# Carry rows of a block group moved into the mask tile by four DMAs instead of one

## The edit

The one DMA of a group becomes one for every four blocks (four DMAs, or two for a group of 8), each with a semaphore of its own. The first of them holds the four blocks that are counted first. TensorE waits ahead of every fourth block for the piece that holds it. The data moved, their place and the order of TensorE's work stay as they were.

```diff
+    PIECE = 4
+    PIECES = G // PIECE
...
-        carry_in = [sem(f"carry_in{i}") for i in range(2)]
+        carry_in = [[sem(f"carry_in{i}_{n}") for n in range(PIECES)] for i in range(2)]
...
             def move_carries(number, b, size):
 
                 pool.wait_ge(carries_copied, number + 1)
-                first = b % SLOTS
-                pool.dma_start(masks[0:1, first:first + size, :].rearrange("a s (c r) -> a (s c) r", c=CHAINS),
-                               carries_sb[number % 2][CHAINS * (G - size):CHAINS * G, :])\
-                    .then_inc(carry_in[number % 2], 16)
+                for n in range(size // PIECE):
+                    end = b % SLOTS + size - n * PIECE
+                    rows = CHAINS * (G - (n + 1) * PIECE)
+                    pool.dma_start(masks[0:1, end - PIECE:end, :].rearrange("a s (c r) -> a (s c) r", c=CHAINS),
+                                   carries_sb[number % 2][rows:rows + CHAINS * PIECE, :])\
+                        .then_inc(carry_in[number % 2][n], 16)
...
             def count_block(carried_in, i, last):
                 for g, (b, size) in enumerate(groups_of(last)):
-                    if i == b:
-                        pe.wait_ge(carry_in[g % 2], carried_in + (g // 2 + 1) * 16)
+                    if b <= i < b + size and (i - b) % PIECE == 0:
+                        piece = (i - b) // PIECE
+                        fewer = sum(1 for _, in_g in groups_of(last)[g % 2:g:2] if in_g // PIECE <= piece)
+                        pe.wait_ge(carry_in[g % 2][piece], carried_in + (g // 2 + 1 - fewer) * 16)
```

## The computation

```python
support = input @ weight
mask = (adj != 0).astype(support.dtype)
rank = jnp.cumsum(mask, axis=1)
deg = rank[:, -1:]
k = jnp.minimum(deg, float(MAX_NEIGH))        # MAX_NEIGH = 100
pos = rank - (deg - k)
w = mask * jnp.where(pos > 0, DECAY ** (k - pos), 0.0)   # DECAY = 0.5
out = w @ support + bias
# then, around it
x = _layernorm(x + out, axis=-1)
```

## Baseline

| what | value |
|---|---|
| median of 3 runs | 727.62 us (726.85 to 729.18) |
| the profiled execution | 727.23 us, its span 725.5 us |
| TensorE busy | 623.6 us (86%) |
| ScalarE busy | 552.9 us (76%) |
| VectorE busy | 392.0 us (54%) |
| GpSimd busy | 58.6 us (8%) |
| load queue, share of the 16 DMA engines | 91.5% |
| HBM read | 270.57 MB, 376 GB/s over the span |

### One profiled run, no edit

How to read it: one execution, slowest core, us unless ns; L and a number is a source line. 1 busy time by engine, 2 the same in 40 slices (tenths; PEclk the granted TensorE clock), 3 DMA queues, 4 the chain that set the end, 5 groups by cost and what they waited for, 6 DMA issues and landing times.

```text
span 725.5 us, 10446 instructions
## 1 busy us (share of the span) xinstructions
PE 623.6 (86%) x3402; PEld 241.0 (33%) x3467; DVE 392.0 (54%) x736; ACT 552.9 (76%) x614; POOL 58.6 (8%) x126
## 2 busy tenths in 40 slices
PE   2746999898888998898888988889988998989994
PEld 2611333243333433243333433334332433334332
DVE  0875454556546564556554664555555565546612
ACT  0234999778788887778788887788877787888994
POOL 5050000001000010001000010000100010000100
PEclk9998999999999999999999999999999999999997
DMA  8999999999999999999999999999999999999300
GB/s 247 422 407 419 413 409 407 409 407 416 409 414 411 430 409 415 407 408 416 407 420 418 408 396 408 411 408 408 376 418 412 387 398 384 409 428 373 130 17 15
DMA packets 21030, 274.03 MB, mean 378 GB/s; under 512 B 3377, under 2 KB 3441, under 8 KB 4497
## 3 DMA queue, kind: packets, MB, share of 16 engines
q1 hardware_dynamic: 18896, 269.79, 91.5%
q0 software_dynamic: 2032, 2.93, 1.2%
q10 hardware_dynamic: 80, 1.05, 0.7%
HBM read 270.57 MB, written 2.10 MB: 376 GB/s over the span
## 4 chain that ended last, share of the span: by engine, by line
DMA 68%; PE 11%; DVE 11%; issue 6%; POOL 1%; ACT 1%; SPq 1%; DVEq 1%; POOLq 0%
DMA adj_ring<-in_adj_blocks 66%; DVE masks L409 7%; PE count L605 4%; PE acc L613 4%; DMA left_half<-support 2%; PE totals L579 1%; DVE left_wts L456 1%; POOL left_support L311 1%; DVE support L449 1%; DVE sums L463 1%; SPq L210 0%; DVEq L512 0%; DVE halves L486 0%; ACT wts L384 0%; PE acc L629 0%
## 5 line engine op out<-in xcount | busy, mean ns | idle before, releaser
L384 ACT ACTIVATE wts<-count 128x1024 uint16<-128x1024 f32 x512 | 498.9, 1023 | 109.9 <-PE count L605 109.9
L409 DVE TENSOR_SCALAR masks<-adj_ring 128x1024 bf16<-128x1024 f32 x512 | 325.0, 687 | 272.9 <-DMA adj_ring<-in_adj_blocks 233.1
L605 PE MATMUL count<-masks,within 128*128 128x512 bf16 x986 | 302.4, 386 | 14.8 <-DMA masks<-carries_sb 8.1
L613 PE MATMUL acc<-wts,support 128*128 128x512 bf16 x998 | 302.5, 382 | 7.4 <-ACT sums L365 5.5
L613 PEld LDWEIGHTS acc<-wts,support 128*128 128x128 f16 x1024 | 100.6, 98 | 133.0 <-ACT sums L365 11.0
L579 PE MATMUL totals<-masks,one_row 128*32 128x512 bf16 x1024 | 103.5, 400 | 47.4 <-DVE masks L409 47.4
L605 PEld LDWEIGHTS count<-masks,within 128*128 128x128 bf16 x1024 | 78.2, 99 | 130.3 <-issue 61.7
L579 PEld LDWEIGHTS totals<-masks,one_row 128*32 128x32 bf16 x1024 | 26.2, 94 | 151.2 <-DVE masks L409 104.0
L300 POOL DMA_DIRECT2D masks<-carries_sb x34 | 20.9, 615 | 543.6 <-ACT carries_sb L356 543.6
L456 DVE TENSOR_SCALAR left_wts<-carries 64x512 uint16<-64x512 f32 x34 | 23.6, 694 | 17.6 <-PE carries L596 16.7
L352 ACT ACTIVATE totals_sb<-totals 128x512 bf16<-128x512 f32 x34 | 20.3, 597 | 8.3 <-PE totals L579 7.7
(11 more groups left out here) (76 smaller groups left out, 137.1 us busy)
## 6 DMA issues: line engine op xcount, KB each, us to landing
adj_ring<-in_adj_blocks SPq DMA_DIRECT2D x128, 2048.0 KB, 18.1
out<-result POOLq DMA_DIRECT2D x7, 256.0 KB, 7.9
x_cols<-in_x_columns ACTq DMA_DIRECT2D x1, 1024.0 KB, 8.1
x_cols<-in_x_columns SPq DMA_DIRECT2D x1, 1024.0 KB, 11.8
masks<-carries_sb POOLq DMA_DIRECT2D x30, 32.0 KB, 6.5
out<-result SPq DMA_DIRECT2D x1, 256.0 KB, 2.0
left_support<-support POOLq DMA_DIRECT2D x8, 4.0 KB, 7.6
left_half<-support POOLq DMA_DIRECT2D x4, 2.0 KB, 11.2
```

The lines of the kernel that those rows point to most:

```text
L384: act.activation(wts[i % WTS][:, :].bitcast(u16), count[i % 2][:, :], ACT.Relu, scale=128.0).then_inc(wts_ready, 1)
L409: dve.tensor_scalar(masks[:, slot(i, last), :], adj_ring[i // LOAD % RING][:, i % LOAD, :], 0.0, None, ALU.not_equal).then_inc(mask_ready, 1)
L605: add = mm(count[i % 2][:, rows], within[:, :], mask_of(i, c, last), start=True, stop=True, skip_group_check=True)
L613: add = mm(acc[c][:, :], support[:, BLOCKS - 1 - i, :, :].rearrange("p s d -> p (s d)"), wts[i % WTS][:, c * RUN:(c + 1) * RUN], start=i = ...
```

## Expected

The prediction took the matrix loads to set the pace through most of the span. It added 4 us for 94 more small DMAs to 727.6 us, with nothing won, giving about 731 us, between 712 and 760.

## Measured

Run time stayed within half a per cent, up by 0.28%.

The kernel with four moves for a group takes 729.54 us (median of 20 runs, 728.39 to 731.03) against 727.61 us: a ratio of 1.0028, 95% interval 1.0022 to 1.0035. It is 1.9 us slower. The profiled execution took 730.59 us, about 1 us above the median of its kernel.

What follows compares the result with a forecast made beforehand.

Steps and rivals of the forecast that it cites:

- The loads set the pace, and what a move costs is what it takes from them: Matrix loads pace most of the span; each of 34 carry moves costs them 0.77 us, some 26 us in all.
- The bytes and their one partition are left alone, so the loss stays: Carry moves: the change keeps bytes and single destination partition, only turning 34 moves into 128; no saving counted in the sum.
- The fast rival: Quarter bursts into one partition pass between load packets; half of 26 us saved, about 714 us; faster overall had chance 0.34.
- The slow rival: Each piece stalls loads like a whole move: 72 us, about 800 us; a third, 752; slower overall had chance 0.50.
- 94 DMAs at 0.04 us, 4 us: GpSimd's queue: 94 more small DMAs at about 0.04 us each add about 4 us.
- The first wait shorter by perhaps 3 us, and absorbed: TensorE's wait before the first block shrinks perhaps 3 us, but left_half comes later; behind the loads both give 0 us.

## Review

### Why the prediction was right, and which of its terms were not

The prediction was 731 us, by 4 us for 94 more small DMAs, with nothing won; measured were 729.54 against 727.61 us. The direction and the range held. That the size came near is in part luck: the 4 us rested on a price some six times too high, and most of the 1.9 us has a source that the sum did not have. The 0.28% also lies within the 0.3% to which a chance of 0.16 was given, against 0.50 for slower. The loads are the 2 MB pieces of the matrix, 128 in all. Point by point:

**The loads set the pace, and what a move costs is what it takes from them: right, but mis-sized.** The loss was priced at 0.77 us for each move, 26 us in all, from the bytes missing in a 10 us stretch; with its destination spread the moves cost 31.1 us less. The 0.77 is a mean over 16 DMA engines. VectorE's masks wait for whole loads, and a load is done with its last engine. By the times of the 16 counts of each load's semaphore, read as one from each engine, one engine lost about 1.3 us at each move (a load with a move took 6.2 us, one without 4.9), and stayed behind the others from move to move.

**The bytes and their one partition are left alone, so the loss stays: right, and this is the main cause of the outcome.** Splitting the move did take the stall from all engines but one: the rate no longer dips, and from 100 to 200 us the engines moved 42.31 MB instead of 41.13. But fifteen engines only ran ahead, a middle one by 9.1 us at load 40 where it had been 2.8. The sixteenth still lost its 1.3 us at each move, and the loads were complete no sooner (a load with a move and the load behind it took 11.1 us together, before and after). The test is the kernel before with the same 32 KB moved to 32 partitions of a spare tile, its carries left out of the counts: 696.5 us, the loads at 428 GB/s throughout. So neither the bytes nor the issue of a move was dear, but their common destination, and the change did not touch that. That it is the one partition and not the tile, which changed with it, is argued from the one engine that falls behind and was not tested apart. One engine moves a load packet of 16 KB in 0.61 us, so that the 32 KB of a move would take it 1.2 us. The Trainium skill, "SBUF — State Buffer", section "Door 1: The DMA port swizzle", says that DMA bandwidth depends on how many of 16 ports the partitions reach. The Trainium skill, "DMA: Bandwidth & Descriptors", section "Where 436 GB/s comes from", puts the 16 ports together at 435 GB/s. One partition lies behind one port, and 32 KB at a sixteenth of 435 GB/s are 1.2 us, an estimate from these two pages of the Trainium skill. The 1.3 us agree; that the port is what the slow engine shares with the move is argued from the Trainium skill and the agreement, and no run shows the port itself.

**The fast rival, quarter bursts that pass between the packets and give 714 us: its mechanism came true for fifteen engines and was worth nothing**, for the reason above. A dip in the rate over all engines was read as time lost; it was lost time only on one.

**The slow rival, each piece stalling the loads as much as a whole move, 800 us, or 752 for a third of it: did not come true.** The 11.1 us for two loads held with four pieces, and with eight pieces for a group the kernel took 726.2 us.

**94 DMAs at 0.04 us, 4 us: mis-sized.** The 0.04 us came from a stretch with twelve small DMAs, whose whole lower rate was put down to them. Twelve DMAs of 4 bytes behind every move, 408 in all, cost 2.8 us, 0.007 us each. By that price the twelve explain 0.1 of the 0.5 us of that stretch; what the rest was is not known. The 94 are then 0.6 us. The Trainium skill, "DMA: Bandwidth & Descriptors", section "Why a DMA increments its semaphore by 16 and not by 1", says that all 16 engines post a count for a software DMA, whatever its shape. The trace agrees: the 408 tiny DMAs brought 13,056 packets, 32 for each, which is two for each of 16 engines.

**The first wait shorter by perhaps 3 us, and absorbed: absorbed, yes.** It became 1.3 us shorter (8.1 to 6.8), and the wait for `left_half` behind it 1.4 us longer (5.5 to 6.9), as was argued. With the first group's move left whole and all others in pieces the kernel took 729.6 us, as with all in pieces, so neither this gain nor the later landing of the left supports reached the end.

**TensorE's added waits**, which the prediction did not price, cost nothing: alone they gave 727.3 us.

**What stays open.** Of the 1.9 us, about 0.6 would be the number of DMAs, by the price of the tiny ones. The other 1.3 are not settled. Splitting has a price of its own: where the destinations were spread, four pieces took 3.9 us more than one move. But into the one partition, eight pieces for a group took 726.2 us, 1.7 us less than one move, though they are 222 DMAs more. So the cost there does not grow with the number of pieces. In the profiled executions load 124 (of 0 to 127) was done at 668.9 us before and with eight pieces, and 3.8 us later with four, 1.7 of them in the loads that go with the stores of finished slabs. So the gain of eight comes behind the loads; why four lose is not known.

### What to carry to other kernels

Where a transfer is spread over several DMA engines, it is done with the slowest of them: before a dip in the total rate is priced, look at when each engine finished, since freeing all but one bought nothing here. A small transfer into one partition can cost the loads beside it far more than its bytes (31 us here for 34 moves of 32 KB or less, 0.9 us each); spreading its destination removed that here, in a kernel that leaves the carries out of its counts, and splitting it in time did not.

### What was not expected of the hardware

More bytes moved in a stretch were no sign of earlier loads: the engines of one stream of loads drifted 9 us apart. A software DMA of 4 bytes cost the kernel 0.007 us. A piece of 8 KB needed 6.9 us from issue to landing behind the loads, a whole 32 KB move 6.5 us, so smaller pieces were not sooner there.
